# More shared products ahead of the experts, zeros on TensorE at the start, and four banks for the first layer

## The diff under test

- The blocks of zeros: VectorE clears a tile `blank`, and TensorE multiplies it by itself three times before the first transposes and once behind them, into a bank that nothing reads.
- Batch 0's first layer has four banks instead of two; of its four chunks the Relu of chunks 1 and 3 goes from ScalarE to VectorE.
- The bias `b0t` is loaded on the first queue ahead of `W1`, which now comes behind the second batch's nodes; the wait for the raw weights is split into three.
- `EARLY` goes from 10 to 11, and the fills ahead of the experts from 43 to 48 quarters.
- The banks of the shared units (`UP`, `bank_of`) and of the experts' down products (`DN`) are dealt out anew.
- Silus, copies of logits and gate exponentials on ScalarE, and `shared_up` on VectorE, are put in another order.

```diff
-EARLY = 10
+EARLY = 11
...
-        L1, L2, XT = bank[1:3], bank[3:5], bank[5:7]
+        L1, L2, XT = (bank[1], bank[2], bank[7], bank[0]), bank[3:5], bank[5:7]
...
-        UP = (*bank[1:3], bank[6], bank[0], bank[7], bank[3], bank[4])
-        GT, GU, DN = bank[5], (bank[0], bank[7]), (bank[4], bank[3], bank[6], bank[2])
+        UP = (*bank[1:4], bank[6], bank[0], bank[7], bank[4])
+        GT, GU, DN = bank[5], (bank[0], bank[7]), (bank[4], bank[3], bank[6], bank[1])
+        def l1_bank(m):
+            return L1[m if m < KC else m % 2]
...
         def bank_of(u):
             if u < total_units - LATE:
-                return 0 if u >= EARLY else seq[u][1] % 2
+                return 1 if u > EARLY else u if u < 3 else (u + 1) % 2
             return (u - total_units + LATE) % len(UP)
...
                 load_nodes(0)
+                sp.dma_start(b0t[:], a["b0"].rearrange("h o -> (h o)").rearrange("(p c) -> p c", c=KC)).then_inc(b0_in, 16)
+                load_nodes(1)
                 sp.dma_start(w1[:].rearrange("p h c o -> p h (c o)"),
                              a["W1"].rearrange("h (p c) o -> p h (c o)", c=KC)).then_inc(w1_in, 16)
-                load_nodes(1)
...
-                    if m >= 2:
+                    if m >= KC:
                         pe.wait_ge(l1_exp, m - 1)
+                    if m == 5:
+                        pe.wait_ge(h1_ready, m - 1)
...
                 def bank_free(u):
                     before = bank_before(u)
-                    if u >= total_units - LATE and (before is None or bank_of(u) == 1):
+                    if u >= total_units - LATE and (before is None or bank_of(u) in (0, 2)):
                         pe.wait_ge(hid_ready, E)
                         pe.wait_ge(gxT_ready, E)
                         pe.wait_ge(y_ready, E)
-                    if before is None:
+                    if u == 2:
+                        pe.wait_ge(s2_ready, NT)
+                    elif before is None:
                         pe.wait_ge(l1_exp, NT)
...
+                def keep_busy(n):
+                    for _ in range(n):
+                        nc.tensor.matmul(bank[7][:, 0:2 * P], blank[:, 0:P], blank[:], start=True, stop=True)
+                pe.wait_ge(blank_ready, 1)
+                keep_busy(3)
                 pe.wait_ge(consts, 1)
                 nodes_turn(0)
+                keep_busy(1)
                 pe.wait_ge(w0_in, 16)
...
                 turn_logits(1)
-                fill(3)
+                fill(6)
                 xn_turn(8)
...
                 xn_turn(13)
-                fill(1)
+                fill(2)
                 xn_turn(14)
...
                 invert(1)
-                fill(1)
+                fill(2)
                 invert_rest()
-                fill(4)
+                fill(3)
                 place(3)
-                fill(4)
+                fill(5)
                 invert(2)
...
-                    nc.scalar.activation(h1T[:, b % 2, c, :], L1[c % 2][:], ACT.Relu,
-                                         bias=b0t[:, c:c + 1]).then_inc(l1_exp, 1)
+                    if b or c % 2 == 0:
+                        last = nc.scalar.activation(h1T[:, b % 2, c, :], l1_bank(b * KC + c)[:], ACT.Relu, bias=b0t[:, c:c + 1])
+                    last.then_inc(l1_exp, 1)
...
+                gate_exp(0)
                 copy_logits(1)
                 store_rows(1)
-                gate_exp(0)
                 silu(0, 0)
...
+                silu(0, 1)
+                copy_logits(2)
+                store_rows(2)
                 gate_exp(1)
-                copy_logits(2)
-                silu(0, 1)
-                store_rows(2)
...
                 silu(0, 2)
-                gate_exp(2)
                 copy_logits(3)
                 store_rows(3)
+                gate_exp(2)
+                silu(1, 0)
                 gate_exp(3)
...
-                silu(1, 0)
                 silu(1, 1)
+                silu(1, 2)
...
+                    if b == 0 and c % 2:
+                        link(nc.vector.tensor_scalar(h1T[:, b % 2, c, :], l1_bank(b * KC + c)[:], b0t[:, c:c + 1], 0.0, ALU.add, ALU.max))
...
+                nc.vector.memset(blank[:], 0.0).then_inc(blank_ready, 1)
+                dve.wait_ge(b0_in, 16)
...
                 scale_of(3)
+                shared_up(0, 1)
                 split_low(0)
                 choose(2)
-                shared_up(0, 1)
                 split_high(1)
                 split_low(1)
                 split_rest()
+                shared_up(0, 2)
                 choose(3)
                 split_high(2)
-                shared_up(0, 2)
                 split_low(2)
...
                 cross_of(cross2, RTB, cross2_ready)
+                shared_up(1, 0)
                 split_high(3)
                 split_low(3)
                 dve.wait_ge(spare_done, 1)
                 nc.vector.tensor_copy(spare[:], POS[:, RFIN])
-                shared_up(1, 0)
```

More of the change, by code:

```diff
@@ L157, in main_block @@
             w0 = at("w0", [P, H * O])
+            blank = at("blank", [P, 2 * P])
             w1 = at("w1", [P, H, KC, O])
@@ L211, in main_block @@
         x_in = [sem(f"x_in{b}") for b in range(B)]
-        w0_in, b0_in, small_in, w1_in, b1_in, raw_in = (sem(s) for s in ("w0_in", "b0_in", "small_in", "w1_in", "b1_in", "raw_in"))
+        w0_in, b0_in, small_in, w1_in, b1_in = (sem(s) for s in ("w0_in", "b0_in", "small_in", "w1_in", "b1_in"))
+        gate_in, up_in, down_in, blank_ready = (sem(s) for s in ("gate_in", "up_in", "down_in", "blank_ready"))
         consts, vch, pch = sem("consts"), sem("vch"), sem("pch")
@@ L396, in _ @@
                 load_x(1)
-                sp.dma_start(gate_raw[:], a["gate_w"]).then_inc(raw_in, 16)
-                sp.dma_start(raw[:, 0:SC, :], a["sh_gate"].rearrange("(s p) d -> p s d", p=P)).then_inc(raw_in, 16)
-                sp.dma_start(raw[:, SC:2 * SC, :], a["sh_up"].rearrange("(s p) d -> p s d", p=P)).then_inc(raw_in, 16)
+                sp.dma_start(gate_raw[:], a["gate_w"]).then_inc(gate_in, 16)
+                sp.dma_start(raw[:, 0:SC, :], a["sh_gate"].rearrange("(s p) d -> p s d", p=P)).then_inc(up_in, 16)
+                sp.dma_start(raw[:, SC:2 * SC, :], a["sh_up"].rearrange("(s p) d -> p s d", p=P)).then_inc(up_in, 16)
                 load_nodes(3)
                 load_x(2)
-                sp.dma_start(raw_down[:], a["sh_down"].rearrange("(c p) s -> p c s", p=P)).then_inc(raw_in, 16)
+                sp.dma_start(raw_down[:], a["sh_down"].rearrange("(c p) s -> p c s", p=P)).then_inc(down_in, 16)
                 load_x(3)
@@ L620, in weight_turn @@
                     if j == 0:
-                        pe.wait_ge(raw_in, 64)
+                        pe.wait_ge(gate_in, 16)
+                    elif j == KC:
+                        pe.wait_ge(up_in, 32)
+                    elif j == 3 * KC:
+                        pe.wait_ge(down_in, 16)
                     to = begin_turn(("wt", j))
@@ L638, in first_layer @@
                         pe.wait_ge(turn_sb, turn[("nodes", b)] + 1)
-                    if m >= 2:
+                    if m >= KC:
                         pe.wait_ge(l1_exp, m - 1)
-                    nc.tensor.matmul(L1[c % 2][:], w0[:].rearrange("f (p c) -> f c p", c=KC)[:, c, :], ctxT[:, b % 2, :],
+                    if m == 5:
+                        pe.wait_ge(h1_ready, m - 1)
+                    nc.tensor.matmul(l1_bank(b * KC + c)[:], w0[:].rearrange("f (p c) -> f c p", c=KC)[:, c, :], ctxT[:, b % 2, :],
                                      start=True, stop=True).then_inc(l1_done, 1)
@@ L716, in invert_rest @@
                     pe.wait_ge(resthot_ready, 1)
-                    pe.wait_ge(s2_ready, NT)
+                    pe.wait_ge(sg_ready, 2)
                     for g in range(EG):
@@ L895, in down_full @@
                     elif e == 3:
-                        pe.wait_ge(shid_ready, (EARLY - 2 * SC) // 2 + SC)
+                        pe.wait_ge(shid_ready, 2 * SC)
                     nc.tensor.matmul(DN[e % 4][:], hidT[:, q % 3, 2 * v, :], dn_w[:, q % UP2, 2 * v, :], start=True, stop=False)
@@ L964, in first_layer @@
                         act.wait_ge(l2_done, (b - 1) * TB)
-                    nc.scalar.activation(ex1[:, c % 2, :], L1[c % 2][:], ACT.Exp, bias=b0t[:, c:c + 1])
-                    nc.scalar.activation(h1T[:, b % 2, c, :], L1[c % 2][:], ACT.Relu,
-                                         bias=b0t[:, c:c + 1]).then_inc(l1_exp, 1)
+                    last = nc.scalar.activation(ex1[:, c % 2, :], l1_bank(b * KC + c)[:], ACT.Exp, bias=b0t[:, c:c + 1])
+                    if b or c % 2 == 0:
+                        last = nc.scalar.activation(h1T[:, b % 2, c, :], l1_bank(b * KC + c)[:], ACT.Relu, bias=b0t[:, c:c + 1])
+                    last.then_inc(l1_exp, 1)
                 def second_layer(b, t):
@@ L1018, in _ @@
```

(1 more changed line is left out.)

## What the kernel has to compute

```python
x = x + xattn(ctx_512, layernorm(x), W0, a_self0, a_neigh0, b0, W1, ...)   # two layers, elu after each

def moe(x):                                     # of layernorm(x)
    scores = softmax(xf @ gate_w.T)             # 64 experts, top 6, at most 128 rows each
    hid = silu(g) * u                           # g, u = split(gx @ gate_up_proj), 2 x 192
    routed = scatter_add((hid @ down_proj) * weight)
    shared = silu(xf @ shared_gate_w.T) * (xf @ shared_up_w.T) @ shared_down_w.T
    return routed + shared
x = x + moe(layernorm(x))
```

## The kernel as it stood

| what | before |
|---|---|
| median of 3 runs | 543.1 us |
| profiled execution, its time | 543.84 us |
| its span | 540.7 us |
| granted TensorE clock, mean | 0.997 |
| busy: PE (TensorE) | 522.4 us, 97% |
| busy: DVE (VectorE) | 257.2 us, 48% |
| busy: ACT (ScalarE) | 167.6 us, 31% |
| busy: POOL (GpSimd) | 227.2 us, 42% |

### Its profile

The page is one execution under the profiler, slowest core; times in us unless marked ns, Lnnn a source line. Parts: engine busy times, 40 slices in busy tenths (PEclk is TensorE's granted clock), DMA queues, the critical chain, the costliest instruction groups (busy, mean ns, idle before and its releaser), DMA issues.

```text
span 540.7 us, 8222 instructions
## 1 busy us (share of the span) xinstructions
PE 522.4 (97%) x3015; PEld 355.2 (66%) x3015; DVE 257.2 (48%) x681; ACT 167.6 (31%) x344; POOL 227.2 (42%) x221
## 2 busy tenths in 40 slices
PE   6999999899999999999999999999999999999995
PEld 2445544445466878788778787787887877884432
DVE  1887779999922313423323233133233233244781
ACT  4776697776121121112112121221211211210000
POOL 4062163664162255354354355453544643544000
PEclk9999999999999999999999999999999999999998
DMA  9947286879456599999999999999999999988992
GB/s 301 376 177 265 89 274 223 310 209 404 185 150 224 183 328 326 363 318 336 347 293 338 340 300 335 339 299 362 309 333 352 332 347 354 288 140 166 367 410 86
DMA packets 53996, 155.15 MB, mean 287 GB/s; under 512 B 7296, under 2 KB 8832, under 8 KB 52416
## 3 DMA queue, kind: packets, MB, share of 16 engines
q1 hardware_dynamic: 34192, 109.47, 54.3%
q0 software_dynamic: 16320, 40.39, 31.1%
q10 hardware_dynamic: 3440, 4.72, 2.4%
HBM read 116.28 MB, written 38.28 MB: 286 GB/s over the span
## 4 chain that ended last, share of the span: by engine, by line
PE 65%; DMA 13%; DVE 11%; issue 4%; SPq 2%; ACT 2%; POOL 1%; POOLq 0%; DVEq 0%; ACTq 0%
PE bank L883 28%; PE bank L897 9%; PE bank L752 6%; PE bank L770 6%; DMA out<-y,table 5%; PE bank L872 5%; PE bank L904 5%; PE bank L653 4%; DMA raw_down<-in_sh_down 3%; DMA odd_sum<-y,table 3%; DMA gu_w<-out 2%; DVE x L1173 2%; DVE bn L1176 2%; DVE ones_hi L1238 1%; PE bank L641 1%
## 5 line engine op out<-in xcount | busy, mean ns | idle before, releaser
L883 PE MATMUL bank<-gxT,gu_w 128*128 128x128 f32 x1536 | 182.1, 275 | 0.0
L883 PEld LDWEIGHTS bank<-gxT,gu_w 128*128 128x128 f32 x1536 | 176.5, 192 | 0.3 <-issue 0.3
L1396 DVE TENSOR_TENSOR hidT<-bank,eg 64x128 f32<-64x128 f32 x192 | 55.7, 290 | 185.5 <-ACT eg L1114 183.8
L576 POOL DMA_INDIRECT out<-y,table x33 | 52.2, 1580 | 115.8 <-DVE y L1405 78.6
L752 PE MATMUL bank<-xnT,upT 128*128 128x512 f32 x192 | 88.0, 598 | 1.1 <-ACT sg L1015 0.7
L1104 ACT ACTIVATE gxT<-bank 128x512 f32<-128x512 f32 x64 | 38.2, 597 | 127.0 <-PE bank L872 127.0
L582 POOL DMA_INDIRECT gx<-rows_dram,table x64 | 63.0, 984 | 27.3 <-issue 15.8
L576 POOL DMA_INDIRECT odd_sum<-y,table x31 | 49.0, 1581 | 46.7 <-DMA odd_sum<-y,table 41.6
L1114 ACT ACTIVATE eg<-bank 128x256 f32<-128x256 f32 x64 | 24.6, 384 | 135.6 <-PE bank L883 135.6
L897 PE MATMUL bank<-dn_w,hidT 128*128 128x512 f32 x128 | 65.6, 594 | 0.5 <-DVE hidT L1396 0.5
L752 PEld LDWEIGHTS bank<-xnT,upT 128*128 128x128 f32 x192 | 34.4, 190 | 36.9 <-issue 34.2
(11 more groups left out here) (174 smaller groups left out, 435.0 us busy)
## 6 DMA issues: line engine op xcount, KB each, us to landing
gu_w<-in_gate_up SPq DMA_DIRECT2D x64, 768.0 KB, 9.7
dn_w<-in_down SPq DMA_DIRECT2D x32, 768.0 KB, 11.0
x<-in_x SPq DMA_DIRECT2D x4, 1024.0 KB, 13.8
feat_dram<-feat SPq DMA_DIRECT2D x16, 256.0 KB, 3.5
out<-shid SPq DMA_DIRECT2D x8, 512.0 KB, 3.9
odd_sum<-shid SPq DMA_DIRECT2D x8, 512.0 KB, 4.7
rows_dram<-rows ACTq DMA_DIRECT2D x4, 1024.0 KB, 9.4
gu_w<-out SPq DMA_DIRECT2D x4, 1024.0 KB, 9.8
```

Source lines behind the costliest of these rows:

```text
L576: pool.indirect_dma_start(sums[lane(e)], bass.IndirectOffsetOnAxis(ap=table[:, e:e + 1], axis=0), y[:, e % YB, :], None, compute_op=ALU.ad ...
L883: last = nc.tensor.matmul(GU[e % 2][:, m * P:(m + 1) * P], gu_w[:, e % U, c, m * P:(m + 1) * P], gxT[:, e % 2, c, :], start=(c == 0), stop ...
L1396: last = nc.vector.tensor_tensor(hidT[h[1], q % 3, h[0], :], GU[v][u[1], u[0] * P:(u[0] + 1) * P], eg[g[1], g[0] * P:(g[0] + 1) * P], ALU. ...
```

## Timing with the edit

Change in run time: -0.67%.

The changed kernel takes 538.97 us (median of three, 538.70 to 539.99) against 543.10 before; the ratio is 0.9933 with a 95% interval of 0.9908 to 0.9957. Run again later beside the kernel before (experiment 5), it gave 0.9922 (0.9905 to 0.9938). The profiled execution took 539.99 us, its span is 536.6 us (before 540.7).

What follows compares the result with a forecast made beforehand. TensorE was taken to bound the kernel, so its idle or slow time around the experts decides. Start 2.4 plus middle 2.8 less end 0.9 gives 4.3 us, 543.1 to 538.8 us, range 536.3 to 542.0.

Steps and rivals of the forecast that it cites:

- The start: Batch 0's first layer: four banks and zeros ahead let the second layer begin at about 10.5 instead of 12.88, 2.4 us gained.
- the chain of exponentials: At the start: ScalarE and then VectorE become the limit once banks and zeros are in, second layer at about 10.5 us.
- The step that failed: Lists of the experts, 100 to 150 us: VectorE's work stays the same and shifts with the start, forecast at 2.4 us.
- The middle: 100 to 150 us: five more parts, 4.5 us, move from the experts into TensorE's idle stretch; 2.8 us counted as gain.
- holes that stay open and logits that come late: In the middle: some holes stay and the added parts delay logits a little, leaving 2.8 of 4.5 us.
- VectorE is at 97% from 100 to 150 us: In the middle: VectorE, that busy, sets when the experts' lists are ready; TensorE idles 4.25 us there.
- The end: Behind the experts: the first unit waits for the last expert's scaling; two scalings of 744 ns less statistics cost about 0.9 us.
- The forecast's way to a slower kernel: Longer fill delays the third batch's logits, VectorE waits 3 us, zeros cost 1 us, plus end loss: 544.5 us; slower 0.07.

Runs made afterwards that it cites:

- experiment 5: The changed kernel once more, nothing altered, profiled a second time and timed beside the kernel before: median 540.54 us, ratio 0.9922 (0.9905 to 0.9938).

## Afterwards

### Why the prediction came out right, and the step of it that did not

**Main cause.** The change took 4.1 us off chiefly because TensorE, which bounds the kernel, does five more quarters of the shared products (a quarter is two matmuls of 128x512) ahead of the experts, and the experts begin no later for it. Their stage is 4.34 us shorter, 331.17 us instead of 335.51, which makes 0.87 us a quarter, and it even begins 1.42 us earlier, out of the lead of the start. What sets its beginning is VectorE's lists and the rows gathered by them, not TensorE's own work: with five quarters fewer in the last stretch before the experts TensorE idled 4.18 us for the gathered rows, the first expert began within 0.06 us of where it did, and the kernel took 1.0017 times the kernel before instead of 0.9922 (both on one chip).

That run opened a hole that neither kernel has, since the last stretch held six quarters before the change too; so it does not say what the change's own five, which stand in earlier fills, are worth in the whole time. For that there is the run with all fills, the silus and VectorE's products put back where they were, while the new start and banks stayed. Its expert stage took 335.58 us, as before, and it kept part of the gain: 0.9954 times the kernel before (0.9940 to 0.9967). By the median spans, 540.1 us against 541.5 before and 536.6 to 537.1 changed, the quarters with their order of work bring 3.0 to 3.5 us and the rest 1.4. The ratios of the times (0.9954 against 0.9933 and 0.9922) put only 1.1 to 1.7 us on the quarters, with intervals that meet or nearly meet; that size stays open.

**The start: 2.4 us forecast, 2.46 and 2.14 found in two traces of the changed kernel, by terms that were in part others.** The forecast was that four banks and zeros ahead let the second layer begin at about 10.5 us. It began at 10.72 and 11.04 instead of 12.88, so 2.16 and 1.84 us earlier. A further 0.30 us was gained later: a wait of 0.34 us for `raw_down` is gone, since the raw weights are no longer awaited as one, and the forecast had not counted it. To this extent it is luck that 2.4 was hit. The forecast gave the gain to the banks and the zeros together; with the zeros alone taken out batch 1's first layer came 1.28 to 1.61 us later, with the four banks alone taken out 0.41 to 0.74. The limit that was named, the chain of exponentials, is only one of two: in both traces the second layer began when `W1` had landed (waits of 0.39 and 0.96 us), which now stands behind the second batch's nodes in its queue.

**The step that failed: that VectorE's work stays the same and shifts with the start.** The finished table of the lists came only 1.50 us earlier and the first expert 1.42, not 2.46. A product of 0.68 us for the shared expert now stands ahead of the last split of the lists; before, VectorE did it behind that split, where it then waited for TensorE anyway (0.47 us before, 1.07 after). From the last cross product ahead of that split to the table it takes 9.37 us instead of 8.89. With VectorE's products put back where they were, together with fills and silus, it was 8.89 us again, while six traces with the new order show 9.37 to 9.39; the product was not moved by itself. The other half of the lost lead lies ahead of that, in steps of the lists that took up to 0.3 us longer; why they did is not shown.

**The middle: 2.8 us forecast, 3.3 found (3.1 in the second trace), by other terms.** The forecast took 4.5 us of moved work less 1.7 for holes that stay open and logits that come late; how the 1.7 was found it did not say. Nothing came late: the third batch's logits were turned 3.4 us earlier (113.08 instead of 116.49). All five quarters paid, 4.34 us, and what has to be subtracted is the 1.04 us by which the lists fell back against the start (2.46 less 1.42). Counting idle time in windows gave the wrong measure of what fits: it fell by 2.2 us (4.25 to 2.04), while 3.3 us were won. The forecast's reading that VectorE is at 97% from 100 to 150 us holds up to 140 us; over the whole stretch it is 96%, which changes no term.

**The end: 0.9 us of loss forecast, 0.99 to 1.03 found.** The first unit behind the experts waits 0.95 us for the last scaling, as foreseen. Two scalings of 744 ns less the 0.74 us from the statistics to the next product before would be 0.75; the measured loss is a little more. With the ring of PSUM banks of the late shared units turned by one that wait was gone, and the way from the statistics to the last products was 33.04 us instead of 34.02, as it was before the change (33.03).

So the sum is 2.46 + 3.30 - 1.03 - 0.61 = 4.12 us, where the forecast had 2.4 + 2.8 - 0.9 = 4.3; the last term, a scatter that came late in that one execution, was not seen again when the kernel was profiled a second time (2.14 + 3.08 - 0.99 = 4.23). That the total was hit is partly luck: the 1.7 us taken off for holes and late logits did not occur, the 1.04 us that the lists lost was not foreseen, and the one took the place of the other. The forecast's way to a slower kernel (late logits of the third batch, VectorE waiting 3 us, zeros that delay the first layer by 1 us) did not come about: the first layer began at 5.81 us instead of 5.83, and VectorE's longest wait ahead of the table was 1.07 us, not 3; from which terms its 544.5 us was added up is not said.

### What to carry to other kernels

When a stage starts on another engine's result, ask how much work of the bounding engine fits ahead of it, not how many holes the trace shows: cut the filler and see whether the start moves. If it doesn't, the filler was free, and the idle time that opens says how much fits there: in this kernel's last stretch 4.18 us opened where five quarters had stood, so that stretch was already full. Whatever is put into the chain that makes that result delays it (here a 0.7 us product on VectorE cost 0.5 us), so keep it behind the chain's last step. When PSUM banks are dealt out anew, look at the first user behind a long stage: one turn of the ring was worth 1 us here by the marks.

### What the runs showed of the hardware

Products of zeros bring TensorE up to speed too: with eight of them (6 from 1.25 us, 2 from 4.83) the eight first-layer matmuls took 4.08 us, without them 6.29. The granted clock in the windows reads 1.00 for these first microseconds in either kernel, though four transposes take 1.06 us there and 0.60 at 9.73; at the start the durations tell the speed, not that column. Later the column does show it: after 4.18 us of idling it read 0.50, the lower of the two levels (1.2 of 2.4 GHz), then 0.76, then 1.00. With the fills put back where they were, a wait of 2.06 us and 1.11 us of small fp16 products stood ahead of eight transposes of gathered rows: they took 1.83 us instead of 1.07, and the clock read 0.53 from 122 to 124 us. The Trainium skill, page "TensorE: Matmul & The Clock Gate", section "What's actually happening", says that "the default state is throttled, and activity releases the throttle". The rows at the start and behind the 4.18 us of idling agree.

A filled hole can therefore be worth more than its work: with the 4.18 us hole the first steps of the experts took 1.07 us longer (3.10 us instead of 2.03 up to the first gate product) than with it filled.
